# A vision tower with a product-key expert layer on one core: order of GpSimd's exponentials, of the similarity products and of the spread units

## The edit

GpSimd takes the exponentials of the next block's first tile before it splits the features, and the power covers the last 7 of each head's 8 scores only; the first is e to the zero and is set to 1.0 once. The first similarity product of a block is computed one block earlier, at the end of the block before, and ScalarE's copy of it moves there too. TensorE's spread units follow each other directly: the up matmuls that stood between the units of the first spread and the down matmuls that stood between those of the second come after the spreads. ScalarE's first two GELUs move behind the copy of the second similarity product.

```diff
--- before.py
+++ after.py
@@ -448,6 +448,7 @@
             link(pool.memset(ident[:, :], 0.0))
             pool.affine_select(out=ident[:, :], in_=ident[:, :], compare_op=ALU.not_equal, fill=1.0,
                                base=0, pattern=[[-1, P]], channel_multiplier=1).then_inc(s_const, 1)
+            pool.memset(exps[:, :], 1.0)
             pool.memset(row_exp[:, :], float(np.exp(1.0))).then_inc(s_const, 1)
             pool.memset(neg_half[:, :], -0.5).then_inc(s_const, 1)
             pool.iota(iota8[:, :], pattern=[[1, TOPK]], base=0, channel_multiplier=0,
@@ -512,10 +513,14 @@
 
             def exps_step(T):
                 pool.wait_ge(s_ex, T + 1)
-                pool.tensor_tensor(exps_in[:, :].rearrange("p (h k) -> p h k", h=HEADS), score[:, :, :],
-                                   score[:, :, 0:1].to_broadcast([P, HEADS, TOPK]), ALU.subtract).then_inc(s_em, 1)
+                later = score[:, :, 1:TOPK]
+                e_in = exps_in[:, :].rearrange("p (h k) -> p h k", h=HEADS)[:, :, 1:TOPK]
+                pool.tensor_tensor(e_in, later, score[:, :, 0:1].to_broadcast([P, HEADS, TOPK - 1]),
+                                   ALU.subtract).then_inc(s_em, 1)
                 pool.wait_ge(s_em, T + 1)
-                pool.tensor_tensor(exps[:, :], row_exp[:, :], exps_in[:, :], ALU.pow).then_inc(s_e, 1)
+                pool.tensor_tensor(exps[:, :].rearrange("p (h k) -> p h k", h=HEADS)[:, :, 1:TOPK],
+                                   row_exp[:, 0:HEADS * (TOPK - 1)].rearrange("p (h k) -> p h k", h=HEADS), e_in,
+                                   ALU.pow).then_inc(s_e, 1)
 
             def split_features(i, parts, par):
 
@@ -532,27 +537,21 @@
                                        ring[:, ch % RING, :].rearrange("p (b t) -> p b t", t=16),
                                        act_parts[:, par, :, at:at + 16, 0], ALU.subtract).then_inc(s_lo, 1)
 
-            def block_rests(i, par, last=False):
+            def block_rests(i, par):
                 product_rests(i, par, 0)
                 product_rests(i, par, 1)
-                if not last:
+                exps_step(2 * i + 2)
+                if i + 2 < NBLK:
                     split_features(i + 2, feat_parts[par], par)
+                exps_step(2 * i + 3)
 
             split_features(1, feat_parts[1], 1)
             exps_step(0)
             exps_step(1)
-            block_rests(0, 0)
-            exps_step(2)
-            exps_step(3)
-            for i in range(1, NBLK - 2, 2):
-                for n in range(2):
-                    block_rests(i + n, 1 - n)
-                    exps_step(2 * (i + n) + 2)
-                    exps_step(2 * (i + n) + 3)
-            block_rests(NBLK - 2, 1, last=True)
-            exps_step(TILES - 2)
-            exps_step(TILES - 1)
-            block_rests(NBLK - 1, 0, last=True)
+            for i in range(NBLK - 1):
+                block_rests(i, i % 2)
+            product_rests(NBLK - 1, 0, 0)
+            product_rests(NBLK - 1, 0, 1)
 
 
         @block.scalar
@@ -687,23 +686,22 @@
             copy_sims(3, True)
             split_features(feat_parts[0], 0, 32)
             copy_turned(2)
+            copy_sims(4, True)
 
             def full_block(i, par, loads):
                 other = 1 - par
                 product_parts(i, par, 0, 0, 4)
                 copy_turned(2 * i + 1)
                 product_parts(i, par, 0, 4, 8)
-                copy_sims(2 * i + 2, True)
-                product_parts(i, par, 1, 0, 4)
-                gelus(i + 1, other, 0, 1)
-                product_parts(i, par, 1, 4, 8)
-                gelus(i + 1, other, 1, 2)
+                product_parts(i, par, 1, 0, 8)
                 copy_sims(2 * i + 3, True)
                 if loads is not None:
                     split_features(feat_parts[par], par, loads)
-                gelus(i + 1, other, 2, GATE)
+                gelus(i + 1, other, 0, GATE)
                 copy_turned(2 * i + 2)
                 gelus(i + 1, other, GATE, BQ)
+                if i + 2 < NBLK:
+                    copy_sims(2 * i + 4, True)
 
             for i in range(1, NBLK - 2, 2):
                 for n in range(2):
@@ -828,22 +826,23 @@
                                                        skip_group_check=True)
                         ins.then_inc(s_mom, 1)
 
-            def down_half(i, parts, q, b):
-
-                if b == 0:
+            def down_piece(i, parts, q, first, end):
+
+                if first == 0:
                     pe.wait_ge(s_a, 16 * i + q + 1)
-                for n, (w, x, c) in enumerate(PART_PRODUCTS):
+                for k in range(first, end):
+                    b, n = divmod(k, len(PART_PRODUCTS))
+                    w, x, c = PART_PRODUCTS[n]
                     ins = nc.tensor.matmul(ps[:, q % 2, b * GT:(b + 1) * GT],
                                            down_parts[:, 2 * q + b, w, c * EA:(c + 1) * EA],
                                            parts[:, x, c * GT:(c + 1) * GT],
                                            start=(n == 0), stop=(n == len(PART_PRODUCTS) - 1))
-                if b == 1:
+                if end == 2 * len(PART_PRODUCTS):
                     ins.then_inc(s_d, 1)
 
             def down(i, parts, first, end):
                 for q in range(first, end):
-                    for b in range(2):
-                        down_half(i, parts, q, b)
+                    down_piece(i, parts, q, 0, 2 * len(PART_PRODUCTS))
 
             pe.sem_inc(s_a, 2)
             pe.wait_ge(s_rowf, (HALVES * ROW_USES + 1) * BT)
@@ -900,7 +899,9 @@
 
             def sim(i, par, r, n):
 
-                turns = max(2 * i + r - (0 if r == 0 else 1), 0) if i else 0
+                turns = 2 * i - 1 if i > 1 and r == 0 else 2 * i
+                if r == 0 and n == 0 and i:
+                    pe.wait_ge(s_fsplit, i + 1)
 
                 bank6_free(turns, 2 * (2 * i + r) + n)
                 nc.tensor.matmul(ps[:, 6, :], part_ones[:, :], bias_parts[:, n * 512:(n + 1) * 512],
@@ -978,42 +979,41 @@
             for n in range(2):
                 sim(1, 1, 1, n)
             turn_picks(1, 0, 8)
-
-            def first_spread(i, other):
+            for n in range(2):
+                sim(2, 0, 0, n)
+
+            def first_spread(i, other, sim_halves):
 
                 for u in range(4):
                     spread(i, 0, u)
-                    up(i - 1, other, 1, 2 * u, 2 * u + 2)
                     if u == 1:
-                        turn_picks(i, 1, 4 * i + 4)
+                        turn_picks(i, 1, sim_halves)
 
             def full_block(i, par):
 
                 other = 1 - par
-                first_spread(i, other)
-                up(i - 1, other, 1, 8, 16)
-                sim(i + 1, other, 0, 0)
-                up(i - 1, other, 1, 16, EB)
-                sim(i + 1, other, 0, 1)
-                pe.wait_ge(s_fsplit, i + 2)
+                first_spread(i, other, 4 * i + 6)
+                up(i - 1, other, 1, 0, EB)
                 for u in range(4):
                     spread(i, 1, u)
-                    down_half(i + 1, feat_parts[other], u // 2, u % 2)
                 up(i, par, 0, 0, 16)
                 sim(i + 1, other, 1, 0)
                 up(i, par, 0, 16, EB)
                 sim(i + 1, other, 1, 1)
-                down(i + 1, feat_parts[other], 2, GATE)
+                down(i + 1, feat_parts[other], 0, GATE)
                 turn_picks(i + 1, 0, 4 * i + 8)
                 down(i + 1, feat_parts[other], GATE, BQ)
+                if i + 2 < NBLK:
+                    for n in range(2):
+                        sim(i + 2, par, 0, n)
 
             for i in range(1, NBLK - 2, 2):
                 for n in range(2):
                     full_block(i + n, 1 - n)
             full_block(NBLK - 2, 1)
             last = NBLK - 1
-            first_spread(last, 1)
-            up(last - 1, 1, 1, 8, EB)
+            first_spread(last, 1, 4 * last + 4)
+            up(last - 1, 1, 1, 0, EB)
             for u in range(4):
                 spread(last, 1, u)
             up(last, 0, 0, 0, EB)
```

## What the kernel has to compute

```python
q = batch_norm(einsum('bnd,de->bne', x, w_q)) -> (2, b, n, H=8, 128)
sim = einsum('pbnhd,hkpd->pbnhk', q, keys)            # 2 x 8 heads x 64 keys
sx, ix = top_k(sim[0], 8);  sy, iy = top_k(sim[1], 8)
all_scores = (sx[..., :, None] + sy[..., None, :]).reshape(..., 64)
scores, pk = top_k(all_scores, 8)                      # sorted, largest first
indices = take_along_axis(all_indices, pk)             # of 4096 experts
h = einsum('bnd,bnhkd->bnhk', x, down_embed[indices])
h = softmax(scores) * gelu(h)
out = einsum('bnhk,bnhkd->bnd', h, up_embed[indices])
```

## Baseline

| what | before |
|---|---|
| device time, median of 3 runs | 983.19 us (982.82 to 983.34) |
| profiled execution, its own time | 983.59 us |
| its span in the trace | 981.8 us |
| mean granted TensorE clock | 0.934 |
| TensorE (PE) busy | 835.6 us, 85% |
| VectorE (DVE) busy | 713.7 us, 73% |
| GpSimd (POOL) busy | 495.3 us, 50% |
| ScalarE (ACT) busy | 328.6 us, 33% |
| chain that ended last, by engine | PE 58%, DVE 20%, POOL 11%, issue 8%, ACT 2% |

### Its profile

The page is one execution under the profiler, slowest core; times in us unless marked ns, Lnnn a source line. Parts: engine busy times, 40 slices in busy tenths (PEclk is TensorE's granted clock), DMA queues, the critical chain, the costliest instruction groups (busy, mean ns, idle before and its releaser), DMA issues.

```text
span 981.8 us, 23161 instructions
## 1 busy us (share of the span) xinstructions
PE 835.6 (85%) x9472; PEld 656.8 (67%) x9504; DVE 713.7 (73%) x2361; ACT 328.6 (33%) x549; POOL 495.3 (50%) x246
## 2 busy tenths in 40 slices
PE   7989999899997964619969889789798799799878
PEld 5657788577785753417757677577676577577767
DVE  2766737576643758967878888788788698798980
ACT  0342312423121434204334244253253253343440
POOL 0123021122220446667467667577576675776672
PEclk9999999999998996859989989989899899899979
DMA  9800137100014000000000000000000000000000
GB/s 359 353 1 1 48 166 310 43 0 26 24 47 182 13 2 1 12 1 24 13 1 24 12 2 24 12 2 24 12 2 24 11 3 23 12 2 13 13 13 12
DMA packets 14258, 45.85 MB, mean 47 GB/s; under 512 B 1872, under 2 KB 10704, under 8 KB 12624
## 3 DMA queue, kind: packets, MB, share of 16 engines
q1 hardware_dynamic: 13152, 44.05, 11.7%
q10 hardware_dynamic: 1008, 0.42, 0.2%
HBM read 33.19 MB, written 11.27 MB: 45 GB/s over the span
## 4 chain that ended last, share of the span: by engine, by line
PE 58%; DVE 20%; POOL 11%; issue 8%; ACT 2%; DVEq 0%; POOLq 0%; ACTq 0%
PE ps L946 18%; PE ps L786 10%; POOL exps L518 9%; PE ps L804 6%; PE ps L909 6%; PE ps L933 6%; PE ps L836 5%; DVE arena L1313 5%; PE ps L765 2%; DVE pick L1247 2%; DVE arena L1312 2%; DVE arena L1314 2%; PE ps L866 1%; DVE arena L1315 1%; DVE score L1243 1%
## 5 line engine op out<-in xcount | busy, mean ns | idle before, releaser
L531 POOL TENSOR_TENSOR arena<-arena 128x512 f16<-128x512 f32 x144 | 229.6, 1638 | 90.9 <-ACT arena L656 90.9
L836 PE MATMUL ps<-arena 128*128 128x256 f16 x1728 | 210.6, 284 | 2.3 <-issue 2.2
L946 PE MATMUL ps<-arena 128*128 128x256 f16 x1728 | 202.5, 276 | 2.1 <-issue 1.4
L836 PEld LDWEIGHTS ps<-arena 128*128 128x128 f16 x1728 | 173.7, 102 | 34.7 <-issue 8.5
L518 POOL TENSOR_TENSOR exps<-row_exp,exps_in 128x64 f32<-128x64 f32 x18 | 189.8, 10545 | 1.4
L946 PEld LDWEIGHTS ps<-arena 128*128 128x128 f16 x1728 | 168.3, 99 | 31.7 <-issue 10.3
L656 ACT ACTIVATE arena<-arena 128x512 f16<-128x512 f32 x144 | 105.6, 783 | 102.3 <-DVE arena L1324 101.0
L1324 DVE SCALAR_TENSOR_TENSOR arena<-arena,prod_scale,ps 128x512 f32<-128x512 f32 x144 | 103.0, 746 | 45.3 <-PE ps L933 21.0
L647 ACT ACTIVATE arena<-ps,act_scale 128x512 f32<-128x512 f32 x144 | 98.6, 685 | 100.4 <-PE ps L836 100.4
L786 PE MATMUL ps<-arena 128*128 128x384 f32 x336 | 111.4, 487 | 4.4 <-ACT arena L590 4.4
L463 POOL TENSOR_TENSOR rstd<-var_eps,neg_half 128x3 f32<-128x3 f32 x24 | 20.5, 852 | 184.9 <-DVE var_eps L1060 184.9
(11 more groups left out here) (136 smaller groups left out, 888.4 us busy)
## 6 DMA issues: line engine op xcount, KB each, us to landing
arena<-in_patches SPq DMA_DIRECT2D x4, 1152.0 KB, 13.5
arena<-in_up SPq DMA_DIRECT2D x1, 4096.0 KB, 28.3
up_parts_dram<-arena SPq DMA_DIRECT2D x1, 4096.0 KB, 12.0
arena<-in_down SPq DMA_DIRECT2D x1, 4096.0 KB, 12.8
arena<-up_parts_dram SPq DMA_DIRECT2D x1, 4096.0 KB, 12.3
arena<-in_patches SPq DMA_DIRECT2D x6, 384.0 KB, 15.2
resid_dram<-arena SPq DMA_DIRECT2D x6, 384.0 KB, 2.3
feat_dram<-arena SPq DMA_DIRECT2D x6, 384.0 KB, 2.8
```

Source lines behind the costliest of these rows:

```text
L531: pool.tensor_tensor(act_parts[:, par, :, at:at + 16, 1], ring[:, ch % RING, :].rearrange("p (b t) -> p b t", t=16), act_parts[:, par, :, ...
L836: ins = nc.tensor.matmul(ps[:, q % 2, b * GT:(b + 1) * GT], down_parts[:, 2 * q + b, w, c * EA:(c + 1) * EA], parts[:, x, c * GT:(c + 1) * ...
L946: ins = nc.tensor.matmul(ps[:, 7, r * DIM:(r + 1) * DIM], act_parts[:, par, b, r * P:(r + 1) * P, x], up_parts[:, b, w, :], start=(b == 0 ...
```

## On the chip

The edit saved 3.1% of the run time.

The kernel after takes 952.06 us (median of 4 runs, 951.57 to 955.78), before 983.23 us; the ratio is 0.969, with an interval of 0.967 to 0.972. The forecast was 947 us, between 936 and 959. The profiled execution took 955.78 us (the slowest of the four), its span is 954.0 us, where the one before had 981.8.

What follows compares the result with a forecast made beforehand. The prediction took TensorE to bound a steady block at 66.3 us, narrowly above VectorE's about 64. Savings of 29 us in six steady blocks, 6 in block 0 and at most 1 in the last two made 36: 983.2 to 947 us, range 936 to 959.

Steps and rivals of the forecast that it cites:

- Step 1: VectorE's wait for GpSimd's exponentials, 6.1 us each, goes whole in blocks 0 to 6; the power ends at 771, before 772.
- Step 2: In a steady block after the change, TensorE at 66.3 us becomes the bound by a little; VectorE alone about 64 us.
- Step 3: TensorE's work in a steady block sums to 66.3 us, with 10.7 for the 96 up matmuls behind the second spread.
- Step 4: Whole kernel: six steady blocks give 29 us, block 0 another 6, last two at most 1; 36 us, 983.2 to 947.
- The way to the other side: Bare spreads drop TensorE's clock; 96 up products at 1.2 GHz, 10.7 us more in seven blocks, 1,022 us; slower: chance 0.04.

## Review

### Why the prediction came out on the right side, and where its size was off

The main cause. GpSimd computed the first tile's exponentials behind the feature split, which itself waited for ScalarE's copy behind the block's last similarity product; VectorE waited 49.0 us for them in 8 waits and TensorE beside it. With the exponentials first and the power 56 wide VectorE waits once, 4.5 us. The new order alone, on the kernel before, took 943.3 us; with the shorter power, 938.8 us. The whole change without these two took 994.1 us. So all of the gain from 983.2 to 952.1 us is GpSimd's part, the earlier and shorter exponentials, 45 us, and the two other parts, the similarity product moved to the end of the block before and the spread units with nothing between them, give back 13.

Step 1, the wait for the exponentials goes whole in blocks 0 to 6: right. These are seven of the 8 waits. The eighth stands ahead of block 0, where GpSimd was idle until the scores arrived; it is the one of 4.5 us that is left. The power was forecast to end at 771 in a block where VectorE would ask at 772; in the kernel after it ends 2.7 us ahead of VectorE, 1.3 of it by the shorter power, which the sum had not counted. Time up to the first steady block fell by 6.8 us, 6 were forecast.

Step 2, TensorE becomes the bound, by a little, because the moved product stands at the end of its block: right. In a steady block VectorE has its one-hots ready and waits 4.01 us until TensorE has spread them, while TensorE waited 4.68 us earlier in the same block for the second one-hots: the place where the product stood before. With that product alone put back from the whole change the kernel took 938.5 us, and TensorE waited for VectorE again, 1.69 us. The prediction had a block at 66.3 us with TensorE as the bound and at about 64 with VectorE, and did not ask what GpSimd's part would bring alone. From these two numbers the other parts cost an estimate of 6 times 2.3, 14 us; measured are 13, and 64.98 us for a steady block with GpSimd's part alone.

Step 3, a steady block takes 66.3 us: mis-sized. It took 67.56 on average. The term that was too small is that of 10.7 us for the 96 up matmuls behind the second spread, which was priced at 2.4 GHz throughout: they took 12.5 us on average. The other terms came out within 0.5 us of theirs and made up 0.5 of the 1.8. Behind bare spread units the first 48 of them took 6.02 to 7.49 us in the six steady blocks, the next 48 took 5.40, as at 2.4 GHz; the block with 6.02 is the shortest, 66.21 us, and the others took 67.24 to 68.44. In one of these the granted clock was 0.76 from the second spread to the end of the up matmuls and 1.00 behind them. With matmuls between the units again the 48 took 5.40 in all six, a steady block 66.05 us and the kernel 946.0.

The Trainium skill, page "TensorE: Matmul & The Clock Gate", section "What's actually happening", says that a gate passes all or half of the clock pulses of TensorE by how busy it has lately been. The trace agrees in kind: the slow rows follow a wait of 2.4 to 4.9 us and a thin stretch of small matmuls with gaps. A long wait isn't needed for it: with the moved product back in its old place no wait over 1.1 us stood ahead of the second spread, and the first 48 up matmuls behind it still took 6.14 us or more in every steady block.

Step 4, the sum of 36 us: the spans of the traces give 27.8. The six steady blocks gave 21.8 us instead of 29, the last two and the tail cost 0.8 instead of giving 1. The medians give 31.2 us, so 952 against a forecast of 947. The traced execution took 3.7 us more than the median of its kernel, so a part of what step 3 lacks belongs to that execution alone.

The way to the other side, a low clock on all 96 up matmuls behind the spread in each of seven blocks, 75 us: right in kind, far too large. The clock came back within the first 48; in a block where these took 7.31 us the excess was 7.31 - 5.40 = 1.9 us, not 10.7.

What stays open: the 96 up matmuls behind the first spread also ran slowly in three of the six steady blocks (12.03 to 12.32 us, 10.65 to 10.85 in the others), and no run isolates that. What a product placed in TensorE's 4.7 us wait would bring, with the other half elsewhere, wasn't tried.

### What to carry to other kernels

When an engine in program order holds a short job that waits for the end of a block and a long one whose input is ready, put the long one first: here that alone was worth 40.7 us of 983. Work moved out of a wait is not free: look at whether TensorE has a wait at the new place; the moved similarity product cost 7.2 us here, as it left some 5 us of idle time behind and landed where the next spread was already due. When a change has several parts, time them apart: no kernel here was measurably faster than the one with GpSimd's part only.

### What the runs showed of the hardware

- The power costs by the element: 10.55 us for 64 elements in each partition, 9.27 for 56, so 0.16 us for each of the eight. It took 10544 to 10547 ns in all 18 uses in the kernel before, with VectorE at different work beside it.
- What GpSimd did beside it decided whether VectorE slowed down. The one-hot comparison of 8192 elements took 4.42 us with GpSimd idle (the first one in the kernel before, at 349.61), 4.42 us beside the power, and 5.38 to 5.40 beside GpSimd's subtractions. One block of the kernel before:

```profile
710.25 10.54 POOL L518 TENSOR_TENSOR exps<-row_exp,exps_in 128x64 f32<-128x64 f32 x1
...
716.44 4.42 DVE L1313 TENSOR_TENSOR arena<-iota_row,turned 128x8192 f16<-128x8192 f16 x1
...
726.03 15.19 POOL L531 TENSOR_TENSOR arena<-arena 128x512 f16<-128x512 f32 x8 [5.24 <-ACT arena L656]
...
734.68 5.40 DVE L1313 TENSOR_TENSOR arena<-iota_row,turned 128x8192 f16<-128x8192 f16 x1
```

  Both sides lost time: eight of these subtractions took 15.19 us with VectorE's one-hots beside them and 10.42 later in the block. The Trainium skill, page "GPSIMD Engine Reference", section "1. Specifications", says that the two engines share their SBUF interfaces, with contention when a VectorE instruction runs in a two-port mode or reads two inputs from SBUF. The comparison reads two, and the 5.40 and 15.19 us agree. Its 4.42 us beside the power do not: the power reads SBUF as well, and neither engine lost time.
- In this kernel a low TensorE clock cost time only where TensorE was the bound. Behind bare spreads the first 48 up matmuls took 6.14 us or more with the similarity product in its old place as well, and that kernel was as fast (938.5 us) as the one without bare spreads (938.8 us), although its mean granted clock was 0.934 against 0.944.
